# Order of TensorE, ScalarE and VectorE at the turn from one pair of atom groups to the next, in a graph network layer

## What was changed

The same instructions run in another order at the turn. TensorE puts an output product between the transposes of each half instead of behind both. ScalarE, which did two exponentials and then two logarithms for every group, goes half by half in steps 2 and 3 and takes some exponentials ahead of the logarithms of the unit before. VectorE adds the second group's first output half after, and no longer ahead of, the softplus of that group's first half. Steps 4 to 8 are as they were. In the first pair, the transposes are only written as units.

```diff
--- before.py
+++ after.py
@@ -611,27 +611,46 @@
             act.wait_ge(s_eb, 1)
             large = act.value_load(flag[0:1, 0:1], min_val=0, max_val=1)
 
-            def softplus(i, s, q, short):
-
+            def exponential(i, s, q, h, short):
 
                 n = PER * i + 2 * (s - 2) + q
-                lo = bank(s, q)
-                for h in range(2):
-                    act.wait_ge(s_pe, 2 * n + h + 1)
-                    kw = {"bias": bias[:, s - 2:s - 1]} if s > 2 and not short else {}
-                    nc.scalar.activation(e[:, q, h * HALF:(h + 1) * HALF], ps[:, lo + h, :], ACT.Exp,
-                                         **kw).then_inc(s_exp, 1)
+                act.wait_ge(s_pe, 2 * n + h + 1)
+                kw = {"bias": bias[:, s - 2:s - 1]} if s > 2 and not short else {}
+                nc.scalar.activation(e[:, q, h * HALF:(h + 1) * HALF], ps[:, bank(s, q) + h, :], ACT.Exp,
+                                     **kw).then_inc(s_exp, 1)
+
+            def logarithm(i, s, q, h, short):
+
+                n = PER * i + 2 * (s - 2) + q
                 one = expb[:, s - 2:s - 1] if s > 2 and short else 1.0
-                for h in range(2):
-                    act.wait_ge(s_exp, 2 * n + h + 1)
-                    nc.scalar.activation(t[:, q, h * HALF:(h + 1) * HALF], e[:, q, h * HALF:(h + 1) * HALF],
-                                         ACT.Ln, bias=one).then_inc(s_log, 1)
+                act.wait_ge(s_exp, 2 * n + h + 1)
+                nc.scalar.activation(t[:, q, h * HALF:(h + 1) * HALF], e[:, q, h * HALF:(h + 1) * HALF],
+                                     ACT.Ln, bias=one).then_inc(s_log, 1)
 
             def all_pairs(short):
                 with act.Fori(0, PAIRS) as i:
-                    for s in range(2, STEPS):
+                    exponential(i, 2, 0, 0, short)
+                    logarithm(i, 2, 0, 0, short)
+                    exponential(i, 2, 0, 1, short)
+                    exponential(i, 2, 1, 0, short)
+                    logarithm(i, 2, 0, 1, short)
+                    logarithm(i, 2, 1, 0, short)
+                    exponential(i, 2, 1, 1, short)
+                    exponential(i, 3, 0, 0, short)
+                    logarithm(i, 2, 1, 1, short)
+                    exponential(i, 3, 0, 1, short)
+                    logarithm(i, 3, 0, 0, short)
+                    logarithm(i, 3, 0, 1, short)
+                    exponential(i, 3, 1, 0, short)
+                    logarithm(i, 3, 1, 0, short)
+                    exponential(i, 3, 1, 1, short)
+                    logarithm(i, 3, 1, 1, short)
+                    for s in range(4, STEPS):
                         for q in range(2):
-                            softplus(i, s, q, short)
+                            for h in range(2):
+                                exponential(i, s, q, h, short)
+                            for h in range(2):
+                                logarithm(i, s, q, h, short)
 
             with act.If(large == 0):
                 all_pairs(short=True)
@@ -799,14 +818,14 @@
                     for h in range(2):
 
                         before = s == 2 and not (isinstance(i, int) and i == 0)
-                        if before and (h == 0 or q == 0):
+                        if before and q == 0:
                             add_x(i - 1, q, h)
                         dve.wait_ge(s_log, 2 * n + h + 1)
                         half = slice(h * HALF, (h + 1) * HALF)
                         nc.vector.scalar_tensor_tensor(out=target[:, q, half], in0=t[:, q, half], scalar=CAP,
                                                        in1=ps[:, lo + h, :], op0=ALU.min,
                                                        op1=ALU.max).then_inc(s_u, 1)
-                        if before and h == 1 and q == 1:
+                        if before and q == 1:
                             add_x(i - 1, q, h)
                     return
                 nm = (PER - 2) * i + 2 * (s - 3) + q
@@ -1001,20 +1020,21 @@
             pe.wait_ge(s_bias, 1)
 
 
+            def sums(i, q, h):
+
+                n = PER * i + q
+                pe.wait_ge(s_add, 2 * i + q + 1)
+                if not (isinstance(i, int) and i == 0):
+                    pe.wait_ge(s_u, 2 * (n - 2) + h + 1)
+                for j in range(4):
+                    last = nc.tensor.matmul(ps[:, bank(2, q) + h, j * 128:(j + 1) * 128],
+                                            xj_nat[:, q, 4 * h + j, :], ident[:, :], is_transpose=True,
+                                            start=(j == 0), stop=True, skip_group_check=True)
+                last.then_inc(s_pe, 1)
+
             def layer(i, s, q):
                 n = PER * i + 2 * (s - 2) + q
                 lo = bank(s, q)
-                if s == 2:
-                    pe.wait_ge(s_add, 2 * i + q + 1)
-                    for h in range(2):
-                        if not (isinstance(i, int) and i == 0):
-                            pe.wait_ge(s_u, 2 * (n - 2) + h + 1)
-                        for j in range(4):
-                            last = nc.tensor.matmul(ps[:, lo + h, j * 128:(j + 1) * 128],
-                                                    xj_nat[:, q, 4 * h + j, :], ident[:, :], is_transpose=True,
-                                                    start=(j == 0), stop=True, skip_group_check=True)
-                        last.then_inc(s_pe, 1)
-                    return
                 w = w1[:, (s - 3) // 2, :] if s % 2 else w2[:, (s - 4) // 2, :]
                 for h in range(2):
                     if s == 3 and not (isinstance(i, int) and i == 0):
@@ -1036,11 +1056,13 @@
 
             def pair(i):
 
-                layer(i, 2, 0)
+                sums(i, 0, 0)
                 output(i - 1, 0, 0)
+                sums(i, 0, 1)
                 output(i - 1, 0, 1)
-                layer(i, 2, 1)
+                sums(i, 1, 0)
                 output(i - 1, 1, 0)
+                sums(i, 1, 1)
                 layer(i, 3, 0)
                 output(i - 1, 1, 1)
                 layer(i, 3, 1)
@@ -1048,7 +1070,10 @@
                     for q in range(2):
                         layer(i, s, q)
 
-            for s in range(2, STEPS):
+            for q in range(2):
+                for h in range(2):
+                    sums(0, q, h)
+            for s in range(3, STEPS):
                 for q in range(2):
                     layer(0, s, q)
             with pe.Fori(1, PAIRS) as i:
```

## The program it belongs to

```python
xi = ssp(ssp(x) @ W_i + b_i)                  # ssp(v) = softplus(v) - ln 2
xj = segment_sum((rbf @ W_k2f) * ssp(ssp(x) @ W_j + b_j)[idx_j], idx_i)   # 25000 edges
m = xi + xj
for l in range(3):
    y = ssp(m)
    m = m + (ssp(y @ W_res1[l] + b_res1[l]) @ W_res2[l] + b_res2[l])
m = ssp(m)
h = u * x + (m @ W_out + b_out)
out = layernorm(x + h)
```

## The kernel as it stood

| | |
|---|---|
| time, median of 3 | 2394.07 us (2393.42 to 2395.6) |
| profiled execution | 2396.59 us, span 2394.8 us |
| PE busy | 2000.1 us (84%) |
| ACT busy | 2006.3 us (84%) |
| DVE busy | 1713.8 us (72%) |
| POOL busy | 1751.3 us (73%) |
| granted TensorE clock, mean | 0.945 of full speed; 1.00 in the second part |

### One profiled run, no edit

One profiled execution on the slowest core, in us unless ns is written; L12 is line 12 of the kernel. 1 busy time (PEld: TensorE's weight loads), 2 busy tenths in 40 slices (PEclk: granted clock), 3 DMA queues, 4 the chain that ended last, 5 costly groups with the idle time before them and its releaser, 6 DMA issues.

```text
span 2394.8 us, 38125 instructions
## 1 busy us (share of the span) xinstructions
PE 2000.1 (84%) x9118; PEld 1212.1 (51%) x9191; DVE 1713.8 (72%) x4299; ACT 2006.3 (84%) x3726; POOL 1751.3 (73%) x1881
## 2 busy tenths in 40 slices
PE   4667899999930089999999999999999999999996
PEld 3567899999920034444444444444444444444443
DVE  3455799999920068777777777778777777777776
ACT  3456799999910089999999999999999999999996
POOL 7762377555556658888778888888888878888876
PEclk9888999999965599999999999999999999999998
DMA  8999899999943323333333333333333333333331
GB/s 295 405 386 373 270 264 271 252 251 250 246 88 26 30 111 131 140 140 140 140 133 125 126 125 138 133 140 131 140 140 140 140 134 125 126 124 139 131 140 62
DMA packets 141464, 407.38 MB, mean 170 GB/s; under 512 B 18827, under 2 KB 51959, under 8 KB 136776
## 3 DMA queue, kind: packets, MB, share of 16 engines
q1 hardware_dynamic: 101704, 328.79, 38.4%
q0 software_dynamic: 34496, 25.72, 7.5%
q10 hardware_dynamic: 5184, 51.91, 5.4%
HBM read 238.73 MB, written 167.61 MB: 170 GB/s over the span
## 4 chain that ended last, share of the span: by engine, by line
ACT 36%; PE 19%; issue 7%; DVE 2%; POOL 1%; ACTq 1%; POOLq 0%; DVEq 0%
ACT e L622 19%; ACT t L627 17%; PE ps L1024 8%; PE ps L1033 7%; PE ps L1013 4%; DVE uf L806 1%; ACTq L620 1%; POOL message_sums L434 0%; POOL z L485 0%; POOL xj_nat L464 0%; POOL rstd L474 0%; DVE stats L840 0%; DVE z L831 0%; DVE mv L849 0%; POOLq L80 0%
## 5 line engine op out<-in xcount | busy, mean ns | idle before, releaser
L1024 PE MATMUL ps<-ug,w 128*128 128x512 f32 x2352 | 1160.7, 616 | 95.8 <-DVE ug L806 95.7
L806 DVE SCALAR_TENSOR_TENSOR ug<-t,ps 128x512 f32<-128x512 f32 x1176 | 763.4, 686 | 376.9 <-ACT t L627 357.5
L622 ACT ACTIVATE e<-ps 128x512 f32<-128x512 f32 x1372 | 796.2, 657 | 188.3 <-PE ps L1013 157.4
L627 ACT ACTIVATE t<-e,expb 128x512 f32<-128x512 f32 x1176 | 812.5, 771 | 0.0
L1024 PEld LDWEIGHTS ps<-ug,w 128*128 128x128 f32 x2352 | 394.0, 189 | 792.7 <-DVE ug L806 643.1
L434 POOL DMA_INDIRECT message_sums<-comb,rows x196 | 309.9, 1581 | 186.0 <-issue 185.1
L464 POOL TENSOR_TENSOR xj_nat<-xj_nat,xi_nat 128x1024 f32<-128x1024 f32 x98 | 231.9, 2367 | 255.0 <-DMA xi_nat<-atom_layer_results 249.9
L485 POOL TENSOR_SCALAR z<-z,rstd,shift 128x128 f32<-128x128 f32 x784 | 338.0, 448 | 21.3 <-POOL shift L480 21.3
L1013 PE MATMUL ps<-ident,xj_nat 128*128 128x128 f32 x784 | 114.5, 283 | 167.2 <-POOL xj_nat L464 157.3
L700 DVE SCALAR_TENSOR_TENSOR z<-t,ps 128x512 f32<-128x512 f32 x196 | 134.3, 685 | 140.7 <-ACT t L557 81.8
L449 POOL TENSOR_TENSOR x_nat<-x_nat,u 128x1024 f32<-128x1024 f32 x98 | 229.9, 2369 | 6.4 <-DMA x_nat<-in_x_dram 6.4
(11 more groups left out here) (105 smaller groups left out, 2253.3 us busy)
## 6 DMA issues: line engine op xcount, KB each, us to landing
x_nat<-in_x_dram SPq DMA_DIRECT2D x196, 512.0 KB, 5.3
message_sums<-start_rows ACTq DMA_DIRECT2D x36, 1408.0 KB
atom_layer_results<-z SPq DMA_DIRECT2D x98, 512.0 KB, 4.9
xi_nat<-atom_layer_results SPq DMA_DIRECT2D x98, 512.0 KB, 4.6
xj_nat<-message_sums SPq DMA_DIRECT2D x98, 512.0 KB, 3.4
out_dram<-z SPq DMA_DIRECT2D x98, 512.0 KB, 2.6
srow<-source_rows SPq DMA_DIRECT2D x49, 256.0 KB
attr<-in_edge_attr_dram SPq DMA_DIRECT2D x48, 128.0 KB
```

Source lines behind the costliest of these rows:

```text
L622: nc.scalar.activation(e[:, q, h * HALF:(h + 1) * HALF], ps[:, lo + h, :], ACT.Exp, **kw).then_inc(s_exp, 1)
L627: nc.scalar.activation(t[:, q, h * HALF:(h + 1) * HALF], e[:, q, h * HALF:(h + 1) * HALF], ACT.Ln, bias=one).then_inc(s_log, 1)
L806: nc.vector.scalar_tensor_tensor(out=target[:, q, half], in0=t[:, q, half], scalar=CAP, in1=ps[:, lo + h, :], op0=ALU.min, op1=ALU.max).th ...
L1024: nc.tensor.matmul(ps[:, lo + h, :], w, ug[:, q, h * HALF:(h + 1) * HALF], start=bool(s % 2), stop=True, skip_group_check=not s % 2).then_ ...
```

## A guess before measuring

ScalarE was taken to set the pace away from the turn, TensorE to be full at it. A saving of 0.45 us per turn, counted as 0.42 x 48 = 20 us, gave 2374 us, range 2355 to 2393.

## Measured

New time over old: 0.9907, so faster.

The changed kernel takes 2371.98 us (median of 4, 2371.12 to 2373.44) beside 2394.23 us of the kernel before in the same comparison: a ratio of 0.9907, 95% interval 0.989 to 0.9924. The forecast was 2374.

A forecast was written before the change was run, and what follows sets the result against it.

The forecast's parts named there:

- a logarithm moved into ScalarE's wait ahead of the last exponential of step 3: At the turn, a 0.61 us logarithm fills the gap before the last exponential; 0.45 us saved per turn.
- TensorE's reordering is neutral: Ahead of layer 3, TensorE's work is only reordered, so its last product should come about 1537.5 as now.
- a small cost: A logarithm right behind its own exponential waits 0.60 us instead of 0.50; three such places, only the last counted.
- The case for slower: At the turn, later transposes delay exponentials, dependent pairs cost 0.25 us each; net loss 0.2 us, 2404 us; slower 0.12.
- The feared loss: At the turn, later transposes make exponentials wait; with dependent pairs, 0.65 us more than the one filled gap returns.
- The ceiling: Over 48 turns, 52 us lost by ScalarE was taken as the most a gain could be (2342).
- The lost time of a turn: ScalarE's two step 3 groups take 2.61 and 2.84 us against 2.18 undisturbed: 0.43 + 0.66 = 1.09 us.

## Afterwards

### Why the prediction was right

**The mechanism.** The forecast said that a logarithm moved into ScalarE's wait ahead of the last exponential of step 3 is the gain, and that TensorE's reordering is neutral. That held. In the kernel before, ScalarE stood idle 0.52 us at each of 48 turns until TensorE's last product of step 3 came. With that logarithm and exponential swapped in the kernel before and nothing else changed, the time from one pair of groups to the next (the period) fell from 31.227 to 30.901 us and the time to 2377.86 us (ratio 0.9932); in the whole change, to 30.855 and 2371.98 us (ratio 0.9907). With only that swap put back, the changed kernel had 31.180 us and 2395.35 us (ratio 0.9998). So the swap is 0.325 us of the 0.372 us a turn, and it is the main cause.

**The terms of the sum.** The forecast was 0.45 us a turn less a small cost, 0.42 us, 20 us in all. Behind the last exponential the saving is 1.72 - 1.24 = 0.48 us, as expected. The start of that exponential was taken as unchanged, and that is the term that was mis-sized: the first exponential and its logarithm need 1.26 us where the old spacing, idle time included, was 1.12, and 0.14 us go back. Most of it lay in the forecast's own figures, 0.60 us for the exponential and 0.61 for the logarithm, 0.09 us more than 1.12. The other 0.05 us: the logarithm starts 0.63 us after its exponential, and the next exponential 0.63 us after the logarithm. The rows so give 0.34 us a turn for the swap, and 0.326 were measured. The dependence is what takes the room: in the kernel before, a logarithm stood 0.50 us behind the exponential of the other half (1537.53 to 1538.03), in the changed one 0.63 us behind its own (1521.95 to 1522.58), though an exponential lasts 0.60 us in both. The Trainium skill, ScalarE: Activation LUTs, section What ACT_TABLE_LOAD costs, says that back-to-back activations overlap by about 93 ns; the trace has 0.10 us of overlap for the independent two and none for a dependent couple.

The case for slower put the dependent couples at 0.25 us each; its 0.65 us can only be the cost in all, since less the 0.45 us saved it gives the net loss of 0.2 us that the case goes by. The two of step 3 cost 0.15 and 0.13 us, the one at the head of step 2 0.26 us, and that last one lies where it cost the period nothing.

**TensorE.** The forecast had TensorE's last product of step 3 come when it did before, as the work ahead of it is only reordered. That was nearly right: TensorE begins the second group of step 3 5.49 us after the turn's first exponential, where it was 5.54. The new order of TensorE and VectorE cost 0.10 us a turn with ScalarE's old order (period 31.324 us), and gave 0.045 us with ScalarE's new one (30.900 without it, 30.855 with it). By the traces the gain comes from a short wait between the first transposes that is gone, so that the first product of step 3 is there 0.18 us earlier for ScalarE. The feared loss, transposes that come too late for ScalarE, is real (0.16 us idle before an exponential of step 2), but it showed only under ScalarE's old order. ScalarE's other reorderings alone gave nothing (30.900 against 30.901).

That ScalarE's old wait came from TensorE being full is not the whole of it. TensorE's last product of step 3 writes the PSUM bank from which VectorE adds the last output half to `x`. VectorE's row in the kernel before:

```profile
1535.55 0.69 DVE L831 TENSOR_TENSOR z<-ps,x_nat 128x512 f32<-128x512 f32 x1 [0.32 <-PE ps L1033]
```

The addition ends at 1536.24, and the product starts at 1536.38, 0.17 us later than it could have followed the one ahead of it (1536.21, two steps of 0.43 us behind 1535.35). So about a third of the 0.52 us was a wait for this bank. That is read from the trace; no run moved the addition.

**The ceiling.** The lost time of a turn was put at 1.09 us, and 0.37 came back. By ScalarE's rows most of the remainder is the three dependent couples: 0.74, 0.63 and 0.61 us from exponential to logarithm where 0.48 is usual, 0.54 us in all. But that can't simply be had back. With the first couple taken apart, which saved some 0.22 us at that place, the period was 30.900 us, 0.045 longer: VectorE got its first input of the turn later, TensorE with it, and ScalarE was held for their results. With 0.45 us of TensorE's work left out as well, it was 30.876. So neither ScalarE's couple nor TensorE's work alone sets the turn; the traces show a chain from ScalarE's early logarithms through VectorE to TensorE's products of step 3 and back to ScalarE. The other two couples were not tried, no run took work off VectorE, and which is worth shortening next wasn't settled.

**The time.** The forecast of 2374 us was within 2.0 us of the result, partly by luck: 48 x 0.372 = 17.9 us is the change's share of 22.3 us, against the forecast 20. The first part of the kernel, the same code in all, ended at points 11 us apart over the profiled kernels, and 7 us apart in the two compared.

### What to carry to other kernels

When an engine waits inside a group for the last of several inputs, look for work of its own that is already released and stands behind the wait, and compare its length with the gap: here a logarithm ran 0.14 us over a gap of 0.52, which left 0.33 of the 0.48 us that it saved behind. Measure from start to start of a landmark. The list of waits showed 0.52 us of the 1.09 us lost, and an engine whose records overlap can be held for 0.19 us without an idle entry, as ScalarE was with the first couple taken apart, while it counted as busy for 498.75 of 500 us. Look at what an order hands to the other engines too: taking 0.22 us off ScalarE at one place made the period 0.045 us longer, and the same order of TensorE and VectorE cost 0.10 us a turn with the old order of their reader and gave 0.045 with the new one.

### What the runs showed of the hardware

A logarithm that reads the result of the exponential just ahead of it, on the same engine, starts when that one's record has ended, 0.03 us behind: at 128x512 it stands 0.63, 0.61 and 0.74 us behind exponentials of 0.60, 0.58 and 0.71 us. Without the dependence it is 0.48 to 0.50 us. So a dependent couple cost 0.13 to 0.26 us here. Switching between exponential and logarithm for every single instruction cost at most 0.02 us beyond that: the independent exponential behind a lone logarithm starts 0.63 us after it (1522.58 to 1523.21), and in pairs the logarithms of this kind go at 0.61 us (1538.03 to 1539.25). The logarithms with a column as bias are slower than those with a constant, 0.72 us against 0.64 for a single one. The Trainium skill, in the same section of ScalarE: Activation LUTs, puts about 93 ns on each such operand, and the trace agrees (0.08 us).
